# First convolution shared by VectorE and TensorE for both images, gate kept by columns, order of the attention part changed

**Profiler page.** One profiled execution on the slowest core, in us unless ns is written; L12 is line 12 of the kernel. 1 busy time (PEld: TensorE's weight loads), 2 busy tenths in 40 slices (PEclk: granted clock), 3 DMA queues, 4 the chain that ended last, 5 costly groups with the idle time before them and its releaser, 6 DMA issues.

```text
span 158.8 us, 3434 instructions; the slowest of 8 cores (158.1 to 158.8 us)
## 1 busy us (share of the span) xinstructions
PE 151.4 (95%) x1353; PEld 96.3 (61%) x1353; DVE 125.7 (79%) x326; ACT 98.6 (62%) x225; POOL 24.8 (16%) x50
## 2 busy tenths in 40 slices
PE   6998999899999999999999999999999998999993
PEld 2676665466897897755664454355545445758772
DVE  1795778999698999848998995899999986143782
ACT  3888459643243343558698962899999984450270
POOL 6296060840000013000000000000000004500000
PEclk9999999999999999999999999999999999999999
DMA  4822886000000000000000000000000000000001
GB/s 107 223 62 71 173 241 237 2 4 0 4 0 0 4 0 0 0 0 4 2 0 4 0 0 0 4 2 0 0 4 2 0 0 4 0 2 0 0 0 66
DMA packets 2357, 4.86 MB, mean 31 GB/s; under 512 B 483, under 2 KB 1317, under 8 KB 2341
## 3 DMA queue, kind: packets, MB, share of 16 engines
q1 hardware_dynamic: 2063, 4.37, 10.2%
q10 hardware_dynamic: 278, 0.27, 0.5%
HBM read 4.32 MB, written 0.32 MB: 29 GB/s over the span
## 4 chain that ended last, share of the span: by engine, by line
PE 81%; DVE 13%; ACT 2%; issue 2%; POOL 0%; DVEq 0%; POOLq 0%
PE PB L1302 19%; PE PB L1292 15%; PE PB L1268 10%; PE PB L1430 4%; PE PB L1070 3%; DVE x L745 3%; DVE prob L860 2%; PE PB L1280 2%; PE PB L1334 2%; PE PB L1132 2%; PE PB L1472 2%; PE PB L1094 1%; PE PB L1262 1%; ACT prob L541 1%; PE PB L1479 1%
## 5 line engine op out<-in xcount | busy, mean ns | idle before, releaser
L943 DVE TENSOR_SCALAR prob<-t,adder_pack 128x512 f32<-128x512 f32 (+1 forms) x86 | 33.0, 462 | 0.1
L634 ACT ACTIVATE products<-PB,n3a 128x512 f32<-128x512 f32 x52 | 30.2, 886 | 0.6 <-DVE t L996 0.6
L1302 PE MATMUL PB<-prob,adder_pack 128*32 128x512 f32 x152 | 29.8, 596 | 0.0
L1302 PE MATMUL PB<-products,adder_pack 128*32 128x512 f32 x104 | 29.8, 601 | 0.0
L1292 PE MATMUL PB<-prob,adder_pack 128*32 128x256 f32 (+1 forms) x134 | 21.8, 491 | 0.0
L943 DVE TENSOR_SCALAR prob<-t2p,adder_pack 128x512 f32<-128x512 f32 (+1 forms) x57 | 19.8, 425 | 0.8 <-PE PB L1292 0.7
L1292 PE MATMUL PB<-products,adder_pack 128*32 128x256 f32 (+1 forms) x80 | 20.0, 489 | 0.0
L634 ACT ACTIVATE products<-t2p,n2a 128x512 f32<-128x512 f32 (+1 forms) x34 | 18.4, 623 | 2.4 <-DVE t2p L986 1.4
L1268 PE MATMUL PB<-x2p,ffw 128*128 128x256 f32 x72 | 17.4, 382 | 0.0
L1302 PEld LDWEIGHTS PB<-prob,adder_pack 128*32 128x32 f32 x152 | 12.8, 108 | 5.9 <-issue 2.1
L1268 PEld LDWEIGHTS PB<-x2p,ffw 128*128 128x128 f32 x72 | 13.1, 189 | 1.7
(11 more groups left out here) (279 smaller groups left out, 266.1 us busy)
## 6 DMA issues: line engine op xcount, KB each, us to landing
ffw<-in_dw SPq DMA_DIRECT2D x2, 576.0 KB, 7.3
late_pack<-in_late SPq DMA_DIRECT2D x1, 864.0 KB, 10.2
adder_pack<-in_adder SPq DMA_DIRECT2D x1, 407.5 KB, 8.6
attn_pack<-in_attn SPq DMA_DIRECT2D x1, 386.0 KB, 5.3
ffn_pack<-in_ffn SPq DMA_DIRECT2D x1, 320.0 KB, 3.8
depth_pack<-in_depth SPq DMA_DIRECT2D x1, 274.0 KB, 8.0
x_raw<-in_x SPq DMA_DIRECT2D x2, 128.0 KB, 2.7
pos_rows<-postab SPq DMA_DIRECT2D x1, 256.0 KB, 3.4
```

What stands on the lines that cost most here:

```text
L634: act.activation(slot[:, 0:PX] if len(src.shape) == 2 else slot, src, ACT.Abs, bias=bias, scale=0.5).then_inc(unit_act, 1)
L943: dve.tensor_scalar(slot[:, 0:PX] if len(src.shape) == 2 and src.shape[-1] == PX else slot, src, w, None, ALU.max).then_inc(unit_dve, 1)
L1302: ins = mm(PB[P1 * j:P1 * j + P1, 3], sel32[:, P1 - 1 - u % P1:2 * P1 - 1 - u % P1], slot, start=False, stop=False, tile_position=(0, P1 * ...
```

**Starting point.**

| what | value |
|---|---|
| time, median of 3 runs | 160.69 us (160.65 to 161.5) |
| profiled execution: its own time | 160.56 us |
| profiled execution: span of its slowest core | 158.8 us (cores: 158.1 to 158.8) |
| granted TensorE clock | 1.00 in the slowest core, 0.999 to 1.0 over the cores |
| busy, TensorE / VectorE / ScalarE / GpSimd | 151.4 / 125.7 / 98.6 / 24.8 us |
| chain that ended last, by engine | TensorE 81%, VectorE 13%, ScalarE 2% |
| first stretch, 0 to 12.8 us: TensorE / VectorE / ScalarE busy | 10.64 / 8.04 / 8.67 us |
| 12.8 to 39.4 us: TensorE / VectorE / ScalarE busy | 25.24 / 22.03 / 15.83 us |
| 39.4 to 62 us: TensorE / VectorE / ScalarE busy | 22.43 / 20.09 / 7.48 us |
| mean of one matmul of zeros, 128x512 | 440 ns |

**Task.**

```python
x = x + dwconv(x, lpu_w)                     # 3x3, depthwise
x_temp = x
q, k, v = windows(roll(x, -4)) @ qkv_w.T     # 16 heads of 8
attn = (q/|q|) @ (k/|k|).T * exp(min(logits_scale, log 100))
tbl = hard_swish(table @ cpb_w1.T) @ cpb_w2.T        # table: 225 offsets
attn = attn + 16*sigmoid(tbl[relative_position]) + mask
attn = softmax(attn, axis=1)                 # over the 16 heads
o = layernorm(attn @ v @ out_w.T) ; x = rs1*x_temp + o
h = pw1_w @ x ; h = dwconv(h, dw_w) + h ; h = relu(h)**2 ; h = pw2_w @ h
x = rs2*x + layernorm(h * sr_scale + sr_bias)
```

**Patch.** VectorE does six taps of the first convolution for each image and TensorE the other three, for both images; VectorE adds the two parts. The first tap of image 0 goes ahead of the gate. The gate is written with its columns and rows exchanged, so that the table's matmuls read it directly and the spreading copies go. Six matmuls of zeros are issued at the start where there were nine. The value products and their copies go behind image 1's scores. Image 0's sums over heads are inverted on ScalarE by logarithm and exponential, the row sums are added one row at a time, and the magnitude and exponent operations of layer 1's weights move in VectorE's order. The mask comes in on the queue of SyncE. The core of the diff:

```diff
 (SyncE)
+            for half in range(2):
+                sp.dma_start(mask_raw[WT * half:WT * half + WT], dram["mask"][0:C - WT, 0:2 * PAIR + WT]).then_inc(mask_in, 16)
 (GpSimd)
-            pool.wait_ge(gate_dve, 1)
-            expand(pool.tensor_copy, SPANS_ACT, WS).then_inc(spans_pool, 1)
...
-            pool.wait_ge(ls_act, 1)
+            pool.wait_ge(ready_act, 1)
...
             pool.wait_ge(rnorm_dve, 2)
             fuse(0)
+            pool.wait_ge(ready_act, 2)
             pool.wait_ge(sums_dve, 1)
-            centre(1)
             fuse(1)
 (ScalarE)
-            act.wait_ge(gate_dve, 1)
-            expand(act.copy, 0, SPANS_ACT).then_inc(spans_act, 1)
             act.preload_act_table_set("sigmoid_and_others")
...
             squares(0)
-            act.wait_ge(lpu_pe, 1)
-            act.copy(x1[:, 1, 0:PX], PB[:, 7, 0:PX]).then_inc(x1_act, 1)
-            act.copy(x1[:, 1, PX:PX + SHIFT], PB[:, 7, 0:SHIFT]).then_inc(x1_act, 1)
+            selectors(range(0, 2))
             deviations(0)
+            selectors(range(2, GR))
             squares(1)
...
             residual(0)
             residual(1)
+            own.link(act.activation(bn_ln, par[:, COL["v"]:COL["v"] + BNS], ACT.Ln, bias=eps_bn))
+            act.activation(bn_t, bn_ln, ACT.Exp, scale=-0.5).then_inc(bn_ready, 1)
+            exps(0)
+            half_masks(1)
             act.wait_ge(v_pe, B)
             values(0)
             values(1)
-            exps(0)
-            half_masks(1)
+            act.wait_ge(dw_in[1], 16)
+            act.activation(ffw[:, 1, CENTRE], ffw[:, 1, CENTRE], ACT.Identity, bias=one).then_inc(ready_act, 1)
             act.activation(wo_mean[:, :], wo, ACT.Copy, scale=1.0 / C)
             for m in range(HC):
-                act.activation(pw2m[:, m], pw2[:, m], ACT.Copy, scale=-1.0 / C, accum_out=pw2_mean[:, m:m + 1]).then_inc(pw2_act, 1)
-            act.wait_ge(pw2_act, HC)
+                own.mark(act.activation(pw2m[:, m], pw2[:, m], ACT.Copy, scale=-1.0 / C, accum_out=pw2_mean[:, m:m + 1]))
+            act.wait_ge(sums_dve, 1)
+            own.link(act.activation(rsum[:, 0], rsum[:, 0], ACT.Ln))
+            act.activation(rsum[:, 0], rsum[:, 0], ACT.Exp, scale=-1.0).then_inc(rsum_act, 1)
+            own.wait()
             for m in range(HC):
                 act.activation(pw2m[:, m], pw2[:, m], ACT.Identity, bias=pw2_mean[:, m:m + 1]).then_inc(pw2m_act, 1)
+            exps(1)
             act.wait_ge(pw2m_act, HC)
             act.activation(pw2c[:], pw2m[:], ACT.Copy, scale=col("srs"))
-            exps(1)
 (VectorE)
-            dve.scalar_tensor_tensor(diag[:, CENTRE], ident, col("lpu", CENTRE), ident, ALU.mult, ALU.add).then_inc(diag_dve, 1)
-            for t in range(TAPS):
-                if t != CENTRE and t not in DIAG_ACT:
-                    dve.tensor_scalar(diag[:, t], ident, col("lpu", t), None, ALU.mult).then_inc(diag_dve, 1)
+            def local(b, some):
+                acc = rows(x1[:, b, 0:PX])
+                for k in some:
+                    tap = shifted(xp, b, taps[k])
+                    own.link(dve.scalar_tensor_tensor(acc, tap, col("lpu", taps[k]), acc if k else tap, ALU.mult, ALU.add))
+
+            def local_end(b):
+                dve.wait_ge(lpu_pe, b + 1)
+                own.link(dve.tensor_tensor(x1[:, b, 0:PX], x1[:, b, 0:PX], PB[:, local_at(b), 0:PX], ALU.add))
+                dve.tensor_copy(x1[:, b, PX:PX + SHIFT], x1[:, b, 0:SHIFT]).then_inc(x1_dve, 1)
+
+            dve.wait_ge(pad_pool, 2)
+            local(0, range(0, 1))
             dve.wait_ge(gate_pe, 1)
-            own.link(dve.tensor_scalar(gate[:, :], PB[:, 6, 0:CPB], 3.0, 0.0, ALU.add, ALU.max))
+            by_column = gate[:, :].rearrange("p (c r) -> p c r", c=SIDE)
+            offsets = PB[:, 6, 0:CPB].rearrange("p (r c) -> p c r", c=SIDE)
+            own.link(dve.tensor_scalar(by_column, offsets, 3.0, 0.0, ALU.add, ALU.max))
...
+            local(0, range(1, LOCAL_DVE))
+            local_end(0)
+            dve.wait_ge(pad_act, 1)
+            local(1, range(0, LOCAL_DVE))
+            local_end(1)
...
-            dve.wait_ge(attn_in, 16)
-            magnitudes()
+            norms(0)
             raw_products(0)
-            norms(0)
-            exponents()
             normalise(0)
             half_masks(0)
             raw_products(1)
+            dve.wait_ge(attn_in, 16)
             norms(1)
+            magnitudes()
...
             maximum(1, 1)
-            head_reciprocal(0)
+            dve.wait_ge(rsum_act, 1)
             probabilities(0, range(2))
-            row_sums(1)
+            row_sums(1, range(1, 2))
             reorder(0)
+            row_sums(1, range(2, RG))
             head_total(1)
             head_reciprocal(1)
...
             depthwise(1, range(0, LATE_CUTS[0]))
+            exponents()
             signs()
 (TensorE)
-            keep_warm(0, 9)
+            keep_warm(0, 6)
             mm(PB[:, 6, 0:CPB], cw1, table, start=True, stop=True).then_inc(gate_pe, 1)
...
-                if b == 0:
-                    pe.wait_ge(x1_dve, 1)
-                else:
-                    pe.wait_ge(x1_act, 2)
+                pe.wait_ge(x1_dve, b + 1)
...
+            local(0)
+            pe.wait_ge(gate_dve, 1)
             for x in range(WS):
-                ins = mm(PB[0:WS * SIDE, 3, 0:NH * WS].rearrange("p (s g h x) -> p x g s h", s=2, g=RG // 2, x=WS)[:, x], spans[:, x].rearrange("p k r -> p (k r)"), cw2,
+                ins = mm(PB[0:WS * SIDE, 3, 0:NH * WS].rearrange("p (s g h x) -> p x g s h", s=2, g=RG // 2, x=WS)[:, x], gate[:, SIDE * x:SIDE * x + WS * SIDE], cw2,
...
             queries_keys(0)
-            local(range(7, TAPS))
-            pe.wait_ge(selt_act, GR)
+            local(1)
             head_norms(0)
-            pe.wait_ge(mask_pool, 1)
-            masks(0, (0, 1), first=True)
             queries_keys(1)
+            pe.wait_ge(selt_act, GR)
             spread_norms(0)
-            positions(0, (0, 1), first=False)
+            positions(0, (0, 1))
+            pe.wait_ge(mask_pool, 1)
+            masks(0, (0, 1))
...
             score(0)
-            values()
             pe.wait_ge(qk_dve, 2)
             spread_norms(1)
-            pe.wait_ge(vbd_act, 2 * B)
-            positions(1, (0, 1), range(0, 1))
+            positions(1, (0, 1))
+            masks(1, (0, 1))
             less_maximum(0)
-            positions(1, (0, 1), range(1, 2))
-            masks(1, (0, 1))
...
             score(1)
             pe.wait_ge(exp_act, RG)
-            keep_warm(3, 10)
+            values()
+            keep_warm(3, 5)
             less_maximum(1)
+            pe.wait_ge(vbd_act, 2 * B)
...
             attend(0, 1)
-            keep_warm(3, 4)
+            keep_warm(3, 2)
             project(0)
```

More of the change, by code:

```diff
@@ L49 @@
 SECOND = (0, 2, 3, 1)
-SPANS_ACT = 5
+LOCAL_DVE = 6
 SIDE = 2 * WS - 1
@@ L187, in build @@
         products = sb("products", [C, B, TAPS, H, W])
-        head_sums = products[:].rearrange("p b t y x -> p b (t y x)")[:, :, 0:4 * PX].rearrange("p b (s n) -> p b s n", s=2)
-        spans = products[:].rearrange("p b t y x -> p (b t y x)")[:, 2 * PAIR + WT:2 * PAIR + WT + WS * SIDE * WS].rearrange("p (x k r) -> p x k r", x=WS, r=SIDE)
+        head_sums = products[:].rearrange("p b t y x -> p b (t y x)")[:, :, 0:2 * PX]
         mask_raw = products[:].rearrange("p b t y x -> p (b t y x)")[:, 0:2 * PAIR + WT]
@@ L246, in build @@
                 "top_dve", "sub_pe", "exp_act", "prob_dve", "pv_pe", "ot_act", "ot_dve", "mean_dve", "proj_pe"))
-        lsq_act, var_pe, res_act, x2_dve, hid_pe, hid_act, dense_pe, sums_dve, h2_act, h2_dve, y_pe = (sem(n) for n in (
-            "lsq_act", "var_pe", "res_act", "x2_dve", "hid_pe", "hid_act", "dense_pe", "sums_dve", "h2_act", "h2_dve", "y_pe"))
+        lsq_act, var_pe, res_act, x2_dve, hid_pe, hid_act, dense_pe, sums_dve, rsum_act, h2_act, h2_dve, y_pe = (sem(n) for n in (
+            "lsq_act", "var_pe", "res_act", "x2_dve", "hid_pe", "hid_act", "dense_pe", "sums_dve", "rsum_act", "h2_act", "h2_dve", "y_pe"))
@@ L308, in spread_at, with local_at @@
             return 4 - 2 * k
+        def local_at(b):
+            return 5 + 2 * b
         def energy(b):
@@ L326, in build @@
         taps = [CENTRE] + [t for t in range(TAPS) if t != CENTRE]
-        DIAG_ACT = (1, 3, 5, 7)
+        local_pe = taps[LOCAL_DVE:]
         VECTOR, SCALAR = range(2)
@@ L388, in _ @@
             sp.dma_start(tiles["ffn"][:, :], dram["ffn"]).then_inc(ffn_in, 16)
-            sp.dma_start(ffw[:, 1].rearrange("p t o -> p (t o)"), taps_of[1].partition_broadcast(C)).then_inc(dw_in[1], 16)
+            taps_of = dram["dw"].rearrange("(m n) -> m n", m=len(DENSE[0]))
+            for m in range(len(DENSE[0])):
+                sp.dma_start(ffw[:, m].rearrange("p t o -> p (t o)"), taps_of[m].partition_broadcast(C)).then_inc(dw_in[m], 16)
```

(69 more changed lines are left out.)

40 lines of the change are left out of this document (12 added, 28 removed).

**Predicted.** ScalarE's queue was to bound the kernel up to the reorder copy, TensorE from the feed-forward part on. Terms of +0.9 and +0.8 us, taken as 1.2 for overlap, gave 161.9 us, range 159.8 to 163.3.

**Effect.** Run time went up by 4.0%.

The change made the kernel slower: the changed kernel took 167.94 us (median of 4 executions, 166.85 to 169.66), the kernel before 160.67 us. The ratio is 1.0398, 95% interval 1.0350 to 1.0447, so about 6.4 us or 4%. The forecast was 161.9 us, range 159.8 to 163.3. The profiled execution is the longest of the four, 169.66 us.

The account below looks back on a forecast made before the run.

Parts of the forecast that it names:

- the three magnitude operations, about 1.0 us, now stand ahead of the maxima: VectorE before image 0's maxima: these operations cut a 1.9 us earlier start to 1.3, maxima from 19.6 instead of 20.9.
- The forecast's own sum: Whole kernel: +0.9 us up to the feed-forward part and +0.8 us for exponents there, of which 1.2 was taken.
- The ScalarE step: Ahead of the reorder copy: ScalarE's longer queue becomes the limit, reaching the copy near 35.0 us; before, it came at 34.79.
- the lead of 1.3 us: Image 0's maxima start 1.3 us earlier; ScalarE's queue was to spend all of it by the reorder copy.
- one more add: Behind the reorder copy: one more add of image 1's row sums now stands there, +0.7 us.
- the saved reciprocal: Image 0's reciprocal taken off VectorE: claimed to buy nothing, as ScalarE is late.
- That adds up to 0.8 us: Feed-forward part near 57 us: two exponent operations, about 0.45 us each, enter a full VectorE and delay TensorE.
- Of which I take 1.2 in all, since some of both may overlap: Final total: of +0.9 before the feed-forward part and +0.8 in it, only 1.2 us was counted.
- The rival that ends faster: Value copies start earlier, ScalarE's queue sets no limit, 1.5 us survive, exponents hidden: 159.6 us; faster by over 0.5% given 0.22.

Follow-up runs that it names:

- all of these edits: Changed kernel with VectorE and GpSimd apart, later waits filled, nine fillers at the start, exponents and reciprocal put back: 163.74 us, ratio 1.0181 to the kernel before.

**Why the prediction was wrong.**

The measured outcome was 4% slower (167.94 us against 160.67), the forecast 161.9 us. Its direction was right. It priced one core on which TensorE always runs at full clock and GpSimd meets nobody; the metric is the longest of eight cores, and two effects that it did not price decide that one.

**Main cause: TensorE's clock falls to half, which the forecast never considered.** It took every TensorE duration from the trace of before, where the granted clock is 1.00 almost throughout, and treated fewer filler matmuls as a pure gain of 0.44 us each. After the change the clock was at 0.50 in up to three stretches: near 10 to 16 us on five of eight cores, near 28 on three, and somewhere between 32 and 44 on all eight; the same eight query matmuls took 2.08 us instead of 1.16. The new split makes it worse, since VectorE now cannot finish image 1 without TensorE's three taps: it waited 1.27 to 1.81 us for them on those five cores and not at all on the other three. With matmuls of zeros added in TensorE's waits alone, and nothing else changed, the ratio to the kernel before fell from 1.0398 to 1.0224, 2.8 us of the 6.4, and six of eight cores ran at full clock.

**Second: "the three magnitude operations, about 1.0 us, now stand ahead of the maxima".** They cost 0.9 us on a core that is undisturbed and 3.3 us on a core where GpSimd's weight product starts among them (2.68 us for one instead of 0.29). In the profiled execution this hit cores 2, 3 and 7, exactly the three longest (167.9, 166.8 and 166.2 us; the others 161.4 to 163.2). Moving the magnitudes and the exponents to their new places in the kernel before, and nothing else, cost 4.8 us.

**The two are chained, both ways.** A blocked VectorE makes TensorE wait, and the clock falls behind the wait. And an early fall of the clock opens the door to the collision: on the three cores that kept their clock at the first queries the magnitude operations were over by 19.7 to 20.2 us, before GpSimd's product began (20.7 to 23.3 us, when its weights had come); on the five others they began only at 20.4 to 21.6 us, and three of these met it. It can also happen without a fall: in another execution, of which there is no trace, a core took 164.2 us at a clock of 1.00. So the shares of the two cannot be told apart cleanly. Keeping the engines apart at the magnitudes in the changed kernel gave only 166.35 us, a ratio of 1.0348 whose interval overlaps that of 1.0398: the clock still fell on every core, and the same edit let GpSimd's zero fills hold up a copy of VectorE just ahead of the first queries (1.19 to 1.60 us instead of 0.17).

**The forecast's own sum.** It put the first queries near 9.6 us (measured 9.98 to 11.03), image 1 near 13.5 (13.63 on the best core), the maxima at 19.6 (19.64 there). These held where the clock did. The ScalarE step failed: ScalarE was to be last at the reorder copy, near 35.0, and the lead of 1.3 us spent in its queue. On the best core the copy came at 35.76, after 1.70 us of idle that ended with TensorE. Image 0's probabilities waited 0.83 us for ScalarE's inverse and took 2.99 us instead of 2.38 beside GpSimd's second product, and still ended 0.4 us sooner than before on this core (33.31 against 33.74). From there to the copy it took 2.45 us instead of 1.03, with TensorE's clock at half; on a core at full clock, with the waits filled, it took 1.30, and the copy came at 34.42. Only the stretch behind the copy went as forecast: the hidden layer started 0.75 us later for it (6.13 against 5.38), where the sum had 0.7 for one more add. Together this is 1.7 us on the best core, where the forecast said 0.9. With the reciprocal on VectorE again the start of the probabilities moved by 0.50 us and the hidden layer only by 0.2, so that the saved reciprocal buys next to nothing, as forecast.

**"That adds up to 0.8 us"** for the exponents in the feed-forward part held: 119.5 us from the hidden layer to the end with them there, 118.6 with them back, 0.9 us.

**"Of which I take 1.2 in all, since some of both may overlap"** was wrong. They follow one another in time and add: 1.7 + 0.9 = 2.6 us on the best core (161.4 us against 158.8 on the same core before). The forecast's own terms added in full would have given 162.4 us (160.7 + 0.9 + 0.8); with the first at its measured size, 163.3 us, for a chip on which all cores are like the best one.

**The rival that ends faster** wanted ScalarE off the path and 1.5 us of the head start surviving. No core showed it: the best ended 2.6 us later, and with the waits filled the best still ended 1.4 us later (160.0 us against 158.6 on the same core before).

What stays open: which cores lose the clock at the first queries. Fillers brought it from five and seven cores of eight (the changed kernel, and the one with the engines kept apart) to two or three in the profiled executions, and to none in one other, but two cores of one execution that started their queries at the same 10.27 us differed in it, and the one with the longer wait just ahead kept its clock. Nine matmuls of zeros at the start instead of six did not remove it. One rival is untested: in every kernel with the new split of the convolution a zero fill of GpSimd holds up VectorE ahead of these queries, in the gate (0.68 to 1.01 us instead of 0.28) or in the copy (1.19 to 1.60 us instead of 0.17), and no run leaves both free.

About 1.8% remain after all of these edits, 2.9 us. On core 4, at full clock, 2.3 us remain (161.1 against 158.8): 0.4 up to the start of image 0's probabilities, 1.9 from there to the hidden layer, and nothing behind it. Of the 1.9, 1.1 is that the probabilities take 3.50 us instead of 2.38 beside GpSimd's product, and 0.8 lies between the reorder copy and the hidden layer, where one more row-sum add stands. The rest is the longest core's lost clock. Neither GpSimd's product nor the row sums were put back by themselves.

**What to carry to other kernels.**

Full clock in the trace of a kernel can hang on how TensorE's waits are spread and filled, as it did here; before moving work off TensorE or cutting fillers, price the same matmuls at half clock too, and follow who waits for them. On eight cores the metric is the longest, so that a collision which needs a DMA to arrive at the wrong moment must be priced as if it happened: look at all the cores, not at one. An order of VectorE's work that looks arbitrary, such as cheap SBUF operations put far ahead of their use, may be what keeps it away from a long GpSimd instruction. An edit that moves a GpSimd instruction out of one operation's way can put it in another's.

**What the runs showed of the hardware.**

A 2.62 us GpSimd product blocks a 0.29 us VectorE operation from SBUF to SBUF for its whole length (2.63 to 2.69 us), a zero fill does so as well (1.01 us instead of 0.28 for the gate's second operation, 1.19 to 1.60 instead of 0.17 for a copy of four columns), and a VectorE product of two SBUF operands beside it is stretched (2.99 and 3.50 us instead of 2.38). The reduction of scores from PSUM beside the same GpSimd product kept its 2.35 us.

In the changed kernel the granted clock fell on core 2, where TensorE had been busy for 3.50 us between 6 and 10 us, and stayed full on core 4, where it had been busy for 2.71; busy time in the profile does not tell which of them falls. On core 2 the falls lasted about 3.4 to 6.8 us, and matmuls took 1.8 to 1.9 times as long meanwhile. Matmuls were also as slow at a recorded clock of 1.00: the 16 table matmuls took 3.23 us instead of 1.85 on core 4 of the kernel with filled waits and on core 0 of the one with the engines kept apart. So the durations should be read beside the clock.
